# Order of the walk in the pair products of a feature-interaction kernel: steps innermost, cross products divided by field

**Profiler page.** One profiled execution on the slowest core, in us unless ns is written; L12 is line 12 of the kernel. 1 busy time (PEld: TensorE's weight loads), 2 busy tenths in 40 slices (PEclk: granted clock), 3 DMA queues, 4 the chain that ended last, 5 costly groups with the idle time before them and its releaser, 6 DMA issues.

```text
span 500.2 us, 12855 instructions
## 1 busy us (share of the span) xinstructions
PE 469.9 (94%) x4720; PEld 447.4 (89%) x4720; DVE 373.9 (75%) x1323; ACT 199.5 (40%) x521; POOL 350.2 (70%) x328
## 2 busy tenths in 40 slices
PE   3994798997999999999999999999999999999997
PEld 1554797997999999999999999999999999999995
DVE  6989999698959779595959595977959594928400
ACT  7648433412434252524242433425242424243432
POOL 6877887787878777777877787877777787780000
PEclk9997989998999999999999999999999999999999
DMA  7511020011120202011111212120201112100000
GB/s 278 178 23 45 14 57 13 14 27 47 20 54 16 56 12 59 13 44 28 25 47 23 48 19 51 16 54 13 56 14 28 44 23 47 23 17 13 7 8 1
DMA packets 22044, 19.66 MB, mean 39 GB/s; under 512 B 7080, under 2 KB 18800, under 8 KB 22016
## 3 DMA queue, kind: packets, MB, share of 16 engines
q1 hardware_dynamic: 11776, 14.04, 9.1%
q0 software_dynamic: 10240, 5.26, 6.9%
HBM read 16.23 MB, written 0.01 MB: 32 GB/s over the span
## 4 chain that ended last, share of the span: by engine, by line
POOL 65%; issue 18%; PE 14%; DMA 1%; DVE 0%; ACT 0%; DVEq 0%
POOL rows L399 65%; PE acc_z L802 3%; PE acc_first L776 3%; PE acc_second L785 2%; PE acc_mlp L862 2%; PE acc_mlp L853 1%; PE acc_mlp L854 1%; PE acc_z L811 1%; DMA ids_all<-in_ids 1%; DMA rows<-in_tbl,ids_all 0%; PE acc_z L819 0%; PE acc_mlp L868 0%; DVE raw L611 0%; PE acc_z L830 0%; PE acc_mlp L855 0%
## 5 line engine op out<-in xcount | busy, mean ns | idle before, releaser
L399 POOL DMA_INDIRECT rows<-in_tbl,ids_all x320 | 349.3, 1092 | 99.3 <-issue 97.2
L776 PE MATMUL acc_first<-diag,pairs 128*127 128x108 f32 x1024 | 138.9, 279 | 6.9 <-DVE pairs L645 6.9
L776 PEld LDWEIGHTS acc_first<-diag,pairs 128*127 128x127 f32 x1024 | 124.6, 192 | 11.0 <-DVE pairs L645 7.2
L785 PE MATMUL acc_second<-diag,pairs 128*89 128x92 f32 x1024 | 102.6, 244 | 0.0
L802 PE MATMUL acc_z<-trip,weights 127*128 127x128 f32 x832 | 98.0, 275 | 1.2 <-ACT weights L968 0.8
L1009 ACT COPY trip<-acc_first 127x432 f32<-127x432 f32 x128 | 66.5, 519 | 78.0 <-PE acc_first L776 76.4
L802 PEld LDWEIGHTS acc_z<-trip,weights 127*128 127x128 f32 x832 | 95.3, 192 | 1.5 <-ACT weights L968 1.0
L785 PEld LDWEIGHTS acc_second<-diag,pairs 128*89 128x89 f32 x1024 | 93.7, 159 | 0.0
L611 DVE STREAM_TRANSPOSE raw<-rows 128x832 f32<-128x832 f32 x16 | 28.4, 1774 | 76.6 <-DMA rows<-in_tbl,ids_all 76.4
L629 DVE COPY diag<-raw 32x416 f32<-32x416 f32 x128 | 73.5, 574 | 3.4 <-DVE raw L611 0.2
L632 DVE TENSOR_TENSOR pairs<-raw 128x288 f32<-128x288 f32 (+8 forms) x288 | 71.4, 323 | 0.0
(11 more groups left out here) (101 smaller groups left out, 403.8 us busy)
## 6 DMA issues: line engine op xcount, KB each, us to landing
ids_int<-in_ids_small SPq DMA_DIRECT2D x17, 384.0 KB
rows<-in_tbl,ids_all POOLq DMA_INDIRECT x320
gram<-trip SPq DMA_DIRECT2D x112, 8.5 KB
trip<-trip SPq DMA_DIRECT2D x90, 18.0 KB
weights<-in_L_rec_W SPq DMA_DIRECT2D x2, 512.0 KB, 8.9
top<-in_W_top SPq DMA_DIRECT2D x2, 512.0 KB, 9.0
pairs<-in_rows_small SPq DMA_DIRECT2D x1, 800.0 KB, 7.0
trip<-trip SPq DMA_DIRECT2D x32, 8.5 KB
```

The lines of the kernel that those rows point to most:

```text
L399: nc.gpsimd.indirect_dma_start(out=rows[t % 2][:, EMB * f:EMB * (f + 1)], out_offset=None, in_=tables[f], in_offset=bass.IndirectOffsetOnA ...
L776: ins = nc.tensor.matmul(acc_first[n % 2][0:FIRST, FIELDS1 * G * x:FIELDS1 * G * (x + 1)], pairs[half % 2][:, t, 0:FIRST], diag[half % 2][ ...
L785: ins = nc.tensor.matmul(acc_second[n % 2][0:SECOND, SECOND_FIELDS * G * x:SECOND_FIELDS * G * (x + 1)], pairs[half % 2][:, t, FIRST:COLS] ...
```

**Starting point.**

| what | us |
|---|---|
| median of three runs | 502.93 |
| the profiled execution's own time | 501.97 |
| its span in the profile | 500.2 |
| TensorE busy, matmuls | 469.9 (94%) |
| VectorE busy | 373.9 (75%) |
| GpSimd busy | 350.2 (70%) |
| ScalarE busy | 199.5 (40%) |
| four products of A times B per half, L645, all 128 instructions | 53.2 |
| products within A, L638, all 256 instructions | 48.7 |
| idle of TensorE until a product of L645, all of it in the first 150 us | 6.9 |
| start of the last tile's transposition on VectorE | 451.54 |
| start of TensorE's matmuls on the last tile's first half | 463.43 |

**Computes.**

```python
# 2048 tokens, 26 fields, one row of 32 numbers per field and token
e = jnp.stack([tbl_0[ids[:, 0]], ..., tbl_25[ids[:, 25]]], axis=1)      # (2048, 26, 32)
def cin_layer(x_prev, x0, W, b):
    return jnp.einsum('bik,bjk,hij->bhk', x_prev, x0, W) + b[None, :, None]
x1 = cin_layer(e, e, W1, b1)            # 128 maps
x2 = cin_layer(x1, e, W2, b2)           # 128 maps
z = jnp.sum(jnp.concatenate([x1, x2], axis=1), axis=-1)
h = jnp.concatenate([z, dense_ctx], axis=1)                             # (2048, 272)
h = jnp.maximum(h @ W_top1 + b_top1, 0.0)                               # 512
h = jnp.maximum(h @ W_top2 + b_top2, 0.0)                               # 256
y = h @ W_top3
```

**Change tried.** All instructions stay, with as many elements. The products within group A now walk over the fields outside and over the 16 steps innermost. The product of A and B, before four pieces of four steps with all 72 pairs, is now four pieces of two fields of A with all nine of B and all 16 steps, and here too the steps are innermost. `raw` has 26 numbers of 4 bytes to a step, `pairs` 216.

```diff
                     for d in range(NA):
                         nc.vector.tensor_tensor(
-                            dst[:, :, OFF_A[d]:OFF_A[d] + NA - d],
-                            x[:, :, A0:B0 - d], x[:, :, A0 + d:B0], ALU.mult).then_inc(half_ready, 1)
+                            dst[:, :, OFF_A[d]:OFF_A[d] + NA - d].rearrange("p t l -> p l t"),
+                            x[:, :, A0:B0 - d].rearrange("p t l -> p l t"),
+                            x[:, :, A0 + d:B0].rearrange("p t l -> p l t"), ALU.mult).then_inc(half_ready, 1)
...
                     for n in range(PIECES):
-                        at = slice(HALF // PIECES * n, HALF // PIECES * (n + 1))
+                        at = NA // PIECES * n
                         nc.vector.tensor_tensor(
-                            dst[:, at, FIRST:FIRST + CROSS].rearrange("p t (a b) -> p t a b", b=NB_),
-                            x[:, at, A0:B0].unsqueeze(3).broadcast_to([P, HALF // PIECES, NA, NB_]),
-                            x[:, at, B0:C0].unsqueeze(2).broadcast_to([P, HALF // PIECES, NA, NB_]),
+                            dst[:, :, FIRST + NB_ * at:FIRST + NB_ * (at + NA // PIECES)].rearrange(
+                                "p t (a b) -> p a b t", b=NB_),
+                            x[:, :, at:at + NA // PIECES].rearrange("p t a -> p a t").unsqueeze(2).broadcast_to(
+                                [P, NA // PIECES, NB_, HALF]),
+                            x[:, :, B0:C0].rearrange("p t b -> p b t").unsqueeze(1).broadcast_to(
+                                [P, NA // PIECES, NB_, HALF]),
                             ALU.mult).then_inc(half_ready, 1)
```

**Forecast.** The prediction took TensorE as the bound, busy 26.69 of 26.69 us a tile. Only the first tile's +3.1 us was added: 502.9 + 3.1 = 506 us, range 501.0 to 520.0, with the gathers as the risk above.

**After the run.** Run time went up by 2.9%.

The changed kernel takes 517.22 us (median of four runs, 513.13 to 523.44), the kernel before 501.94 us (four runs, 500.79 to 503.73): a ratio of 1.029, 95% interval 1.022 to 1.036. It is slower. The profiled execution is the slowest of the four (523.44 us, span 521.7 us), so what its trace shows is larger than the median.

The account below looks back on a forecast made before the run.

Parts of the forecast that it names:

- likeliest case: Whole kernel: only the first tile's longer products add time, +3.1 us, giving 506.0 us; chance 0.52 for slower by over 0.5%.
- TensorE is the bound, VectorE has room behind the second tile: Middle of the run: TensorE busy 26.69 of 26.69 us a tile; VectorE's 21.3 + 3.1 us fit under that.
- A far step costs 1.92 ns an element, so 3.1 us a tile: VectorE's products: 1.92 instead of 1.03 ns an element, 1,728 elements a half, 1.5 us longer a half, 3.1 a tile.
- The first tile's products lie on the path: First tile: TensorE stood idle 6.9 us for these products and the weights are made behind them, so +3.1 us.
- The gathers are a risk above the likeliest case: GpSimd's gathers, close behind TensorE: one starting with the run of products takes 1.84 us against 0.94; up to about 520.
- Price of that risk, 1.5 us a tile from the back-to-back run, up to 520: Gathers held 1.5 us longer by the products, over 14 tiles up to 20 us, less 3 us to spare: about 520.
- There are 3 us to spare at the end, for the products: Last tile: transposition starts at 451.54 us, TensorE comes for the products at 463.43 us, about 3 us to spare.
- The hold grows with the length of the run: Gathers beside VectorE's run of products: if the run gets 1.5 us longer, it may hold the gather as long.

**Why the prediction was right in direction and range, and too low in its likeliest case.**

The forecast was 506.0 us within 501 to 520; measured were 517.22 us against 501.94. The main cause of the loss is that GpSimd's gathers are held by VectorE's products with two inputs, longer than before, so that the gathers, and with them the transpositions, come late: every 28.57 us a tile instead of 27.35. Two runs show that such operations do this: unused operations with two inputs, added to the old kernel from the third tile on, made it 16.2 us slower (516.27 against 500.06), and one-input reductions of the same length did nothing (500.7), though they made VectorE busier.

Where the gathers were held in the changed kernel shows in its trace. VectorE makes a tile's products in two halves. In the first half they stand back to back; in the second half one-input comparisons stand between the products within A and of A and B. Above their usual 0.94 us each, the 20 gathers of a tile took 2.45 us in all before and 3.67 after, which is the whole growth of the spacing. In the first halves it went from 2.00 to 2.31 us, in the second halves from 0.45 to 1.36. So three quarters come in the second halves, mostly from single products of A and B, grown from 0.45 to 0.85 us, that meet a gather.

- **TensorE is the bound, VectorE has room behind the second tile.** Right for the old kernel. With one-input operations added VectorE is busy for 84% of the span instead of 75%, at the same time (ratio 1.001). In the changed kernel the gathers have 71% of the chain that ended last and TensorE 5%.
- **A far step costs 1.92 ns an element, so 3.1 us a tile.** Right in mechanism, too low in size: VectorE's two groups grew by 67.5 us over 16 tiles, 4.2 us each. The rate came from additions that read far in one input and write dense. Here the output goes far too, and with dense inputs that alone took the operation from 484 to 863 ns; far inputs alone took it to 711. The Trainium skill, "SBUF — State Buffer", section "Door 1: The DMA port swizzle", has lines of 16 bytes in SBUF and a penalty for every access that goes to a new line. The trace agrees that both steps, which go to a new line with every element, cost: 711 and 863 ns against 484.
- **The first tile's products lie on the path.** Right where TensorE sets the end: with the new walk in the first tile alone the kernel took 504.3 us against 500.06, +4.2 us where 3.1 were forecast, the same mis-sized rate, and the work on the weights begins 4.05 us later. But this was the only term of the sum, and in the changed kernel's trace the chain runs through the gathers from the start, so these 4.2 us can't be taken as a part of the 15.3 us that were lost.
- **The gathers are a risk above the likeliest case.** This is the step that failed: the gathers set the end, and their term was left out of the sum. A gather of 1.84 us, against 0.94 us for most, had shown the hold at work in the old kernel, and its gathers came every 27.35 us, already slower than TensorE's 26.69 us a tile, so they had no room for more.
- **Price of that risk, 1.5 us a tile from the back-to-back run, up to 520.** Near in size, and in part by luck. The gathers lost 1.22 us a tile, but only 0.31 of it in the run of products in the first halves, which the price went by: that run grew from 2.8 to 4.7 us, and the longest hold in it, of the fourth to the fifteenth tile, from 3.49 to 3.81. The other 0.91 us came in the second halves, which the price left out. In the traced execution, the slowest of the four, 5.5 us more come from gathers of the second tile; up to that tile's products the kernel with the new walk in the first tile alone runs the same program, and these gathers took 22.7 us in all there instead of 33.7.
- **There are 3 us to spare at the end, for the products.** That looked at the wrong meeting point. TensorE waits for late gathers first in the look-ups of the small tables, whose results wait for a reduction that follows the transposition: 8.1 us in 150 to 450 us, 1.1 before. For products it waited 1.1 us behind 130 us.
- **The hold grows with the length of the run.** Only partly. Two-input operations in the dense walk added to the run, which made it 4.2 us long, lengthened the longest hold from 3.5 to 5.0 us; with the new walk the run is 4.7 us long, and yet the longest hold is only 3.8 us, of the fourth to the fifteenth tile. And the product of A and B alone in the new walk, 48.4 of the 67.5 us, took the kernel only to 1.012 and left the gathers' spacing at 27.32 us, while the products within A alone, 19 us, took it to 1.021 and 27.99 us. The gathers start at other places against the products in each kernel, and a hold is paid only where they meet. That this matters is shown, as the tiles of the old code came every 27.35 us in one kernel and every 26.59 us behind a changed first tile; that it explains the difference between the two parts was not tested.

The Trainium skill, "SBUF — State Buffer", section "Who interferes with whom", states: "A DVE instruction with two SBUF inputs contends with a GpSimd instruction that reads SBUF". The trace agrees for these gathers, which read their row numbers from SBUF, beside the products within A and of A and B: they were held for up to 5.0 us from the third tile on, and not beside the one-input reductions: 17 gathers that started beside one took 1.01 us at most. It doesn't agree beside the products within B and C, which follow. The page infers that the making of descriptors isn't held by such products, as it needs the write side; what was held here is the gather as a whole, and which part of it was not separated.

Open: why the nine products within B and C, also with two inputs and back to back for 2.2 us, let gathers through. The 239 gathers of the eight traces that ran beside nothing else took 0.96 to 1.02 us. Open too: why the same additions for the weights held a gather for 5.71 us in the changed kernel and let three in a row through in 0.95 to 0.98 us in the kernel with the new walk in the first tile alone.

**What to carry to other kernels.**

Before lengthening VectorE's two-input operations, look at what GpSimd issues beside them: idle time on VectorE doesn't make them free when gathers run near the bound's pace. A one-input operation between them gave the gathers a gap where the products took 0.45 us, but where a product took 0.85 us a gather that met it was held all the same. Add up what the gathers take over their usual time by stage, over many tiles: the longest hold in sight need not be what changed. Price a strided walk by a row in which the same operand strides, the output above all. When two engines run within a few per cent of each other, take the term of the second into the likeliest sum.

**What the runs showed of the hardware.**

- Products with two inputs in SBUF, back to back on VectorE, held an indirect gather of GpSimd of 0.94 us for up to 3.5 us (before), 4.5 us (changed), 5.0 us (two-input operations added) and once 8.5 us (only the products within A changed), through 35 further two-input additions and one copy of 0.17 us. The hold outlasts single instructions of 0.2 to 0.5 us.
- A single two-input product of 0.85 us between one-input comparisons made the gather that met it take 1.5 to 1.6 us, twelve times in the fourth to the fifteenth tile of the changed kernel; in the kernel before, where the product took 0.45 us, no gather of these tiles' second halves took over 1.24 us.
- Not every run of two-input instructions holds: 239 gathers beside nothing but the nine products within B and C took 0.96 to 1.02 us.
- 288 elements of 4 bytes: 484 ns all dense, 701 with one and 711 with two inputs in 104-byte steps, 863 with the output in 864-byte steps.
- 0.45 us reductions of one input from SBUF, 112 of them, cost neither the gathers nor the kernel anything: 26.85 us a tile against 27.35, and 500.7 us against 500.06 (ratio 0.999 to 1.003).
